# Beta by a sigmoid and the first filter tap on ScalarE, fewer waits on TensorE, x transposed one place later

### What does this kernel compute?

```python
x = x[:, :, ::2, :]                      # every second row: three blocks of 128 rows
probs = softmax(einsum('bsqd,bskd->bsqk', x, x) / sqrt(D))
h = probs @ x
x = layernorm(h)
q = silu(causal_dwconv(x @ Wq, conv_q_w)) # four taps
k = silu(causal_dwconv(x @ Wk, conv_k_w))
v = silu(causal_dwconv(x @ Wv, conv_v_w))
beta = sigmoid(x @ Wb)                   # 4 heads
q = l2norm(q); k = l2norm(k)
A = tril(einsum('bhnid,bhnjd->bhnij', k * beta, k), -1)   # chunks of 32
fir_short = causal_dwconv(v, fir_short_w) # three taps
```

### What does the change do?

ScalarE computes beta with one Sigmoid; before it computed Exp, and VectorE added one and took the reciprocal. The short filter's first product (`fir_first`) goes from VectorE to ScalarE. TensorE no longer waits for some semaphores whose condition another wait already implies. `transpose_x` stands behind the first half of the first projection.

```diff
-                    pe.wait_ge(*xnT0_copied.before(n))    # transpose_x
-                    pe.wait_ge(*xnT1_copied.before(n))
...
                 def scores(n):
                     pe.wait_ge(*xT01_copied.now(n))
-                    pe.wait_ge(*xT2_copied.now(n))
-                    pe.wait_ge(*h_ready.before(n))
                     if n > 1:
                         pe.wait_ge(*hvk_ready.now(n - 2))
+                    else:
+                        pe.wait_ge(*xT2_copied.now(n))
...
-                    if j == 0:
+                    if j == 0 and 0 in halves:    # project
                         pe.wait_ge(*xnT0_copied.now(n))
                         pe.wait_ge(*xnT1_copied.now(n))
-                    pe.wait_ge(*(taps_done(n - 1, j + 3) if j < 3 else taps_done(n, j - 3)))
+                    elif 0 in halves:
+                        pe.wait_ge(*(taps_done(n - 1, j + 3) if j < 3 else taps_done(n, j - 3)))
...
-                    pe.wait_ge(*sq_ready.now(n))    # head_values
-                    pe.wait_ge(*h_ready.now(min(n + 1, NB - 1)))
-                    pe.wait_ge(*hvk_ready.before(n))
+                    if 0 in part:
+                        pe.wait_ge(*sq_ready.now(n))
...
-                    pe.wait_ge(started, 1)    # transpose_head_values
...
-                    pe.wait_ge(*silu_done.now(n, 6))    # v_to_tokens
...
-                    pe.wait_ge(*fir_step.now(n))    # fir_to_tokens
...
-                    pe.wait_ge(started, 1)    # k_kb
-                    pe.wait_ge(*kbT0_copied.now(n))
-                    pe.wait_ge(*kbT1_copied.now(n))
+                    if b == 0:
+                        pe.wait_ge(*kbT0_copied.now(n))
+                        pe.wait_ge(*kbT1_copied.now(n))
...
+                    if 0 <= b < NB:    # step of TensorE
+                        project(b, 0, (0,))
                     if 0 <= a < NB:
                         transpose_x(a)
-                    if 0 <= b < NB:
-                        project(b, 0, (0,))
...
-                def exp_beta(n):
+                def beta_gate(n):
                     act.wait_ge(*hvk_ready.now(n))
-                    act.wait_ge(*beta_step.before(n))
-                    act.activation(eb[:, :].rearrange("p (b h) -> p b h", b=BLK), hvk[:, :, 2 * NH:],
-                                   ACT.Exp, scale=-1.0).then_inc(eb_ready.sem, 1)
+                    act.wait_ge(*vbs_ready.before(n))
+                    act.activation(beta[:, :].rearrange("p (b h) -> p b h", b=BLK), hvk[:, :, 2 * NH:],
+                                   ACT.Sigmoid).then_inc(beta_ready.sem, 1)
+
+                def fir_first(n, a):
+                    act.wait_ge(*silu_done.now(n, 5 + a))
+                    act.wait_ge(*fs_ready.before(n))
+                    act.activation(fsT[:, a, :], VT[:, a, :], ACT.Copy, scale=firw[:, a, FS - 1:FS]).then_inc(fir_begun.sem, 1)
...
                         silu(c, 4)    # step of ScalarE
                         copy_head_values(c)
+                        fir_first(c, 0)
...
                         silu(c, 5)
+                        fir_first(c, 1)
                         copy_k_tokens(c)
...
                         last_tap(b, 1)
                     if 0 <= c < NB:
-                        exp_beta(c)
+                        beta_gate(c)
...
-                def finish_beta(n):    # VectorE
-                    dve.wait_ge(*eb_ready.now(n))
-                    dve.tensor_scalar(b1[:, :], eb[:, :], 1.0, None, ALU.add).then_inc(beta_step.sem, 1)
-                    dve.wait_ge(*beta_step.now(n, 1))
-                    dve.reciprocal(beta[:, :], b1[:, :]).then_inc(beta_step.sem, 1)
...
-                    dve.wait_ge(*beta_step.now(n, 2))    # scales
+                    dve.wait_ge(*beta_ready.now(n))
...
-                def fir_first(n, a):
-                    dve.wait_ge(*silu_done.now(n, 5 + a))
-                    dve.wait_ge(*fs_ready.before(n))
-                    dve.tensor_scalar(fsT[:, a, :], VT[:, a, :], firw[:, a, FS - 1:FS], None, ALU.mult).then_inc(fir_step.sem, 1)
...
-                    dve.wait_ge(*fir_step.now(n, 2 * (lag - 1) + a + 1))    # fir_tap
+                    dve.wait_ge(*(fir_begun.now(n, a + 1) if lag == 1 else fir_step.now(n, a + 1)))
...
                     if 0 <= c < NB:    # step of VectorE
-                        fir_first(c, 0)
                         head_sums(c)
-                        fir_first(c, 1)
                         fir_tap(c, 0, 1)
...
                         tap(b, 2, 1)
-                    if 0 <= c < NB:
-                        finish_beta(c)
```

More of the change, by code:

```diff
@@ L194, in first_phase @@
         mv = sb("mv", [P, BLK, 2])
-        eb, b1, kbs = (sb(f"t{n}", [P, NM]) for n in range(3))
+        kbs = sb("kbs", [P, NM])
         beta = sb("beta", [P, NM])
@@ L243, in first_phase @@
         xnT1_copied = signal("xnT1_copied")
-        eb_ready = signal("eb_ready")
-        beta_step = signal("beta_step", 2)
+        beta_ready = signal("beta_ready")
+        fir_begun = signal("fir_begun", 2)
         tap_done = signal("tap_done", 6)
@@ L256, in first_phase @@
         vtok_copied = signal("vtok_copied")
-        fir_step = signal("fir_step", 6)
+        fir_step = signal("fir_step", 4)
         fs_copied = signal("fs_copied")
```

### What does the profiler show before the change?

One profiled execution on the slowest core, in us unless ns is written; L12 is line 12 of the kernel. 1 busy time (PEld: TensorE's weight loads), 2 busy tenths in 40 slices (PEclk: granted clock), 3 DMA queues, 4 the chain that ended last, 5 costly groups with the idle time before them and its releaser, 6 DMA issues.

```text
span 2392.1 us, 53303 instructions
## 1 busy us (share of the span) xinstructions
PE 2251.9 (94%) x20796; PEld 1635.1 (68%) x20796; DVE 1852.8 (77%) x5111; ACT 1290.8 (54%) x2632; POOL 555.5 (23%) x413
## 2 busy tenths in 40 slices
PE   5999999999799779999999999999999999999997
PEld 4666666666587666777677767776776677767765
DVE  4999999999868367677778777777777667767765
ACT  4888888888624334544454455445544544454452
POOL 1444444444400011121112111111111121112111
PEclk9999999999958879999999999999999999999999
DMA  3776777777778912233224222322233224222300
GB/s 98 231 245 229 229 241 245 236 238 236 247 241 314 378 60 71 71 108 96 78 70 139 91 77 71 125 81 74 70 132 105 71 70 133 77 71 76 125 21 21
DMA packets 224297, 334.44 MB, mean 140 GB/s; under 512 B 113870, under 2 KB 190766, under 8 KB 215342
## 3 DMA queue, kind: packets, MB, share of 16 engines
q1 hardware_dynamic: 219726, 309.01, 39.1%
q10 hardware_dynamic: 2304, 12.58, 1.3%
q0 software_dynamic: 2016, 9.44, 1.0%
HBM read 191.66 MB, written 164.23 MB: 149 GB/s over the span
## 4 chain that ended last, share of the span: by engine, by line
PE 49%; DVE 7%; ACT 6%; issue 4%; POOL 0%; DVEq 0%
PE bank L1662 7%; PE bank L1672 7%; PE bank L1595 6%; PE bank L1475 4%; PE bank L1555 4%; PE bank L1632 4%; PE bank L1571 2%; PE bank L1507 2%; PE bank L1543 2%; ACT L1808 2%; ACT L1803 2%; DVE v_all L2111 1%; PE bank L1503 1%; PE bank L1485 1%; DVE DL L2019 1%
## 5 line engine op out<-in xcount | busy, mean ns | idle before, releaser
L2111 DVE SCALAR_TENSOR_TENSOR v_all<-bank,we,v_all 128x256 f32<-128x256 f32 x576 | 264.9, 476 | 219.3 <-PE bank L1672 214.3
L739 DVE SCALAR_TENSOR_TENSOR Y<-bank,convw,Y 128x383 f32<-128x383 f32 (+2 forms) x576 | 330.6, 602 | 3.2 <-ACT Y L627 2.9
L1672 PE MATMUL bank<-w2e,HE 128*128 128x256 f32 x1152 | 327.9, 395 | 2.4 <-DVE v_all L2111 2.3
L1662 PE MATMUL bank<-v_all,w1e 128*128 128x384 f32 x768 | 289.6, 500 | 2.4 <-ACT HE L1808 2.3
L445 PE MATMUL bank<-pb,wqkv 128*128 128x384 f32 x768 | 282.4, 491 | 1.8 <-DVE Y L739 1.8
L1672 PEld LDWEIGHTS bank<-w2e,HE 128*128 128x128 f32 x1152 | 198.0, 191 | 55.3 <-issue 19.3
L1808 ACT ACTIVATE HE<-bank 128x384 f32<-128x384 f32 x192 | 94.1, 490 | 248.9 <-PE bank L1662 248.2
L1595 PE MATMUL bank<-v_all,w1g 128*128 128x384 f32 x512 | 193.4, 500 | 2.0
L1662 PEld LDWEIGHTS bank<-v_all,w1e 128*128 128x128 f32 x768 | 134.5, 191 | 75.9 <-issue 19.8
L445 PEld LDWEIGHTS bank<-pb,wqkv 128*128 128x128 f32 x768 | 132.1, 191 | 61.1 <-DVE Y L739 8.3
L1786 ACT ACTIVATE first_stage<-bank 32x384 f32<-32x384 f32 (+1 forms) x192 | 92.2, 480 | 135.7 <-PE bank L1583 119.2
(11 more groups left out here) (217 smaller groups left out, 5199.1 us busy)
## 6 DMA issues: line engine op xcount, KB each, us to landing
packa<-pa SPq DMA_DIRECT2D x32, 1932.0 KB, 6.2
v_all<-packa SPq DMA_DIRECT2D x32, 1932.0 KB, 8.1
packb<-pb SPq DMA_DIRECT2D x32, 768.0 KB, 6.1
v_all<-packb SPq DMA_DIRECT2D x32, 768.0 KB, 10.8
toeplitz<-taps SPq DMA_DIRECT2D x128, 190.0 KB, 5.3
toep<-toeplitz SPq DMA_DIRECT2D x32, 760.0 KB, 7.6
packb<-fsk SPq DMA_DIRECT2D x32, 384.0 KB, 2.7
first_stage<-fl SPq DMA_DIRECT2D x32, 384.0 KB, 8.7
```

What stands on the lines that cost most here:

```text
L739: dve.scalar_tensor_tensor(out=Y[:, j, lag:T], in0=proj_bank[j][:, 0:T - lag], scalar=convw[:, j, CK - 1 - lag:CK - lag], in1=Y[:, j, lag: ...
L1662: mm = pe.matmul(bank[6][:, 0:T], w1e[:, a, k, :], YT[s][:, a, :], start=(a == 0), stop=(a == HALF - 1))
L1672: pe.matmul(expert_bank(b), HE[k % 2][:, b * P:(b + 1) * P], w2e[:, k, :], start=True, stop=True)\
L2111: dve.scalar_tensor_tensor(out=HA[s][:, b, :], in0=expert_bank(b), scalar=we[s][:, b, k:k + 1], in1=HA[s][:, b, :], op0=ALU.mult, op1=ALU. ...
```

### How fast was the old version?

| what | value |
|---|---|
| time, median of three runs | 2389.22 us (2379.17 to 2395.04) |
| time of the profiled execution | 2393.8 us, span 2392.1 us |
| whole span, busy | TensorE 94%, VectorE 77%, ScalarE 54%, GpSimd 23% |
| first stage, 409.6 to 509.6 us, busy | TensorE 93.25, VectorE 99.11, ScalarE 83.36, GpSimd 46.12 of 100 us |
| granted clock in that window | 1.00 |

### What happened to the run time?

Run time went up by 1.5%.

The kernel after takes 2412.67 us (median of four runs, 2408.9 to 2434.24), the kernel before 2384.19 us (four runs, 2376.54 to 2395.04). The ratio of their runs is 1.015, 95% interval 1.0111 to 1.019: slower by 1.5 per cent. (The ratios in this document are taken over the runs and differ by up to 0.3 per cent from the quotient of the medians; here the medians are 28.5 us or 1.2 per cent apart.) The profiled execution took 2413.62 us, its span is 2411.7 us.

What follows compares the result with a forecast made beforehand. The prediction took a closed loop through ScalarE's exponentials to bound the first stage, besides a full VectorE. Load 1.28 less 0.25 gave about 1.0 us a step, +32 us over 32 steps: 2421 us, range 2372 to 2442.

Steps and rivals of the forecast that it cites:

- VectorE is full, and loses some 1.1 us of work a step: First stage, VectorE 99 per cent busy: two filter taps and beta's two operations leave, 1.1 us a step, 35 us over 32.
- ScalarE can hold the two taps: First stage, ScalarE: it gains two filter taps of about 0.5 us each, which it can hold.
- The load enters a closed loop and counts in full: First stage, ScalarE: Exp's table load, now just ahead of the scores' exponentials, adds 1.28 us to the loop each step.
- It does not matter where the sigmoid's own table is loaded: First stage, ScalarE at beta: 1.28 us enters the loop wherever the sigmoid's own table lies.
- 0.25 us a step comes back by TensorE's removed waits and an earlier maximum: First stage, TensorE's removed waits and the maximum found earlier: 0.25 us taken off the load's 1.28 us a step.
- The total: Whole kernel: about 1.0 us a step over 32 steps, +32 us, giving 2421 us.
- The other side, 2354 us if the loop had slack: First-stage loop: slack hides the load, VectorE's 1.1 us counts, 2389 - 35 = 2354 us; faster by over 1 per cent: 0.2.

### Why was the prediction right, and where a term was off?

The main cause is the place of a table load. The sigmoid at beta has a table of its own. Exp's table, which beta's Exp used to load in ScalarE's spare time, is therefore loaded ahead of the attention's exponentials, after the third last tap of the convolution. That is 1.28 us within a loop that closes once a step: from one step's normalised rows over TensorE's projections and scores, ScalarE's third last tap, the exponentials, the division, the statistics and the normalisation to the next step's rows. The step grew from 19.20 to 20.44 us. With SiLU in beta's place, whose table is loaded already, and Exp's load still late, it was 20.44; with an Exp there, the same instructions and the load early, it was 19.60. With the sigmoid put alone into the kernel before, it was 20.45 us, and the kernel took 2420.12 us against 2376.4.

The prediction had 2421 us, the measured median is 2412.67 us. Two windows of whole steps say what the engines did, with busy time of TensorE's matmuls and weight loads, VectorE, ScalarE and GpSimd. Three steps of the kernel before:

```profile
415.99:473.60 57.61, 54.25 (x643) 38.95 (x642) 57.09 (x151) 47.64 (x107) 25.95 (x21) 1.00 0.73 237
```

Four steps of the kernel after:

```profile
400.23:481.98 81.75, 72.41 (x859) 52.60 (x858) 73.36 (x185) 72.15 (x153) 35.30 (x28) 1.00 0.69 223
```

Point by point:

- **VectorE is full, and loses some 1.1 us of work a step.** It was full (99.11 of 100 us). Its busy time fell by 0.69 us a step, less than 1.1: it was 57.09 us in three steps before and is 73.36 us in four steps after. A part of what is missing lies in beta's two small operations. They took 0.49 us before from the start of the first to the start of what follows, but stood in a gap between two taps of which one needs the other: the way from the first of these taps to the operation behind the second was 1.47 us before (423.85 to 425.32) and is 1.17 after (428.97 to 430.14), 0.30 less. None of what VectorE lost shortened the step: it now idles 20.44 - 18.34 = 2.10 us a step.
- **ScalarE can hold the two taps.** It can (88.01 of 100 us busy): they last 0.61 us each, and about 0.5 from one start to the next. But VectorE then waits for them. With this part of the change alone the step grew from 19.20 to 19.61 us. The prediction put this at nothing; beside the sigmoid it came to nothing, since the table load ends later still.
- **The load enters a closed loop and counts in full.** So it was. From TensorE's start on the normalised rows to the exponentials it took 9.78 us before (431.96 to 441.74). In the trace after it takes 11.05 us (417.43 to 428.48): 1.27 more. The rest of the loop takes 9.41 us before (441.74 to 451.15) and 9.38 after (428.48 to 437.86). One reading on the way was loose: the division that starts at 427.32 us in the kernel before runs over three blocks until 428.53, and the statistics at 427.82 follow the first block (0.49 us), not all of it. The Trainium skill, "ScalarE: Activation LUTs", section "Table sets: the hidden batching unit", lists a set for exp and another for sigmoid, and advises to batch activations by set. The trace agrees, with three loads a step where there were two. The same page's section "What ACT_TABLE_LOAD costs" gives 1283 ns for the load and about 1380 ns of drain with it. The load's 1283 ns is what the trace shows, but the drain is not seen, and the measurement decides: the exponential starts 1.30 us after the load starts, and this part of the loop grew by 1.27.
- **It does not matter where the sigmoid's own table is loaded.** So it was: that load fell into the wait for a projection, and with SiLU in the sigmoid's place, which takes it away, this wait went from 0.40 to 1.82 us and the step did not change.
- **0.25 us a step comes back by TensorE's removed waits and an earlier maximum.** This is the term that was wrong: nothing came back. With TensorE's part alone the way from the normalised rows to the third last tap was 9.16 us against 9.17, so the removed waits gave nothing. And no earlier maximum could have given anything, as the exponentials wait for the load: with the sigmoid alone the maximum is finished 1.33 us before they start (404.89 and 406.22), and the step is 20.45 us all the same. In the kernel after the maximum is found later, not earlier: it begins 9.43 us after the normalised rows (417.43 to 426.86), against 8.98. VectorE waits 0.46 us for the tap made on ScalarE and 0.29 us for x transposed later, which is more than the 0.64 us that the two taps no longer take there. That costs nothing here, as the maximum is still finished 0.87 us before the exponentials (427.61 and 428.48). So the load counted with nothing taken off: the step grew by 1.24 us and not by 1.0, the stage by 39.1 us and not by 32.
- **The total.** The forecast added its 32 us to 2389.22 us, the median of the first three runs of the kernel before. Nineteen later ones have a median of 2376.4 us. From there to 2412.67 it is 36.3 us. By these the start was 13 us too high and the growth 4 us too small; the two errors have opposite signs, and together they make the 8 us by which the total was too high.
- **The other side, 2354 us if the loop had slack.** It has next to none: where the maximum came 0.39 and 0.45 us later, with TensorE's part alone and with the filter's tap alone, the step grew by 0.35 and 0.41 us.

### What carries over to other kernels?

A table load cost here what its place cost. In spare time it was free; in the loop it cost 1.24 us of its 1.28, and 0.84 us in the kernel whose maximum, the next thing that the exponentials need, was late as well. SiLU's load stands in the same loop in both kernels, between the exponentials and the division; what its removal from there would give was not tried. Before a function on ScalarE is replaced, look which later function used the table that it loaded. And an engine that is 99 per cent busy need not be the only limit: follow the loop that comes back to the same operation one step later, and count what a change adds to it, before counting what it takes from the busiest engine.

### What did the runs show of the hardware?

The granted clock behind the first stage differed from profile to profile, while in the stage it was 1.00 before and after, with TensorE busy 566.82 of 608 us and 570.66 of 647. In the 25 us windows that follow the stage's end (at 643 us before, at 682 us after) the kernel before shows 0.75, 0.50, 0.59, 0.89 and 0.77 of full speed, and the kernel after 0.80, 1.00, 1.00, 1.00 and 1.00. Here 1.00 is the upper level, 2.4 GHz, 0.50 the lower, 1.2 GHz, and a value between them is a mean. In the first of these windows TensorE was busy 16.25 us (0.75) and 16.47 us (0.80), and nothing in that tells the two kernels apart; in the second it was busy throughout in both, at 0.50 and at 1.00. In the profiles of the six experiments the second window has 1.00 each time. A window of the kernel before, from 26 us behind the stage's end:

```profile
669.00:694.00 25.00, 25.00 (x135) 22.71 (x134) 18.56 (x29) 7.07 (x9) 1.07 (x2) 0.50 0.65 223
```

The kernel after, from the same distance:

```profile
708.00:733.00 25.00, 25.00 (x228) 21.47 (x227) 17.31 (x28) 11.26 (x14) 1.08 (x2) 1.00 0.94 337
```

In the same length of time, with TensorE busy throughout in both, 135 matmuls ran in the first window (of before) and 228 in the second (of after). From the last tap of the convolution to the end of the span it is 1748.7 us in this profile of the kernel before, 1729.6 us in that of the kernel after, and 1732.3 to 1737.7 us in those of the six experiments. So the two profiled spans differ by only 19.6 us, though the first stage is 39.1 us longer. The profiled execution of the kernel before, 2393.8 us, is also 17.4 us above the median of its nineteen later runs. What sets the clock there was not tried.
